# Last layer norm folded into the router of a mixture-of-experts stage; stored rows made by GpSimd and ScalarE, in a 1-core decoder-layer kernel

**Profile.** The page is one execution under the profiler, slowest core; times in us unless marked ns, Lnnn a source line. Parts: engine busy times, 40 slices in busy tenths (PEclk is TensorE's granted clock), DMA queues, the critical chain, the costliest instruction groups (busy, mean ns, idle before and its releaser), DMA issues.

```text
span 758.4 us, 17158 instructions
## 1 busy us (share of the span) xinstructions
PE 725.0 (96%) x5856; PEld 654.1 (86%) x5857; DVE 399.6 (53%) x1000; ACT 361.2 (48%) x936; POOL 443.8 (59%) x508
## 2 busy tenths in 40 slices
PE   8999999979999999988999889999999999999996
PEld 4677777859999999987999757999999999999995
DVE  2566777675756544323999994333333333333331
ACT  2344334444766444425999535534344344443441
POOL 6577777776777777775776401354444544545442
PEclk8999999999999999989999999999999999999999
DMA  9334444443333363463998995112222122122221
GB/s 296 106 100 139 133 134 126 137 130 97 92 101 102 103 215 105 138 203 81 250 278 207 309 360 196 29 35 35 38 38 35 35 35 41 35 35 36 40 35 22
DMA packets 75812, 88.29 MB, mean 116 GB/s; under 512 B 11952, under 2 KB 66032, under 8 KB 75632
## 3 DMA queue, kind: packets, MB, share of 16 engines
q0 software_dynamic: 19824, 43.93, 23.6%
q1 hardware_dynamic: 52256, 40.11, 17.9%
q10 hardware_dynamic: 3680, 3.54, 1.4%
HBM read 75.82 MB, written 11.73 MB: 115 GB/s over the span
## 4 chain that ended last, share of the span: by engine, by line
PE 79%; DVE 7%; issue 7%; POOL 5%; ACT 1%; DMA 1%; DVEq 0%; POOLq 0%; ACTq 0%
PE ps L1747 18%; PE ps L1755 18%; PE ps L2053 10%; POOL G L332 5%; PE ps L1031 5%; PE ps L485 4%; PE ps L1287 3%; PE ps L552 2%; PE ps L478 2%; PE ps L526 2%; PE ps L576 1%; PE ps L450 1%; PE ps L1289 1%; PE ps L1707 1%; PE ps L1736 1%
## 5 line engine op out<-in xcount | busy, mean ns | idle before, releaser
L332 POOL DMA_INDIRECT G<-in_rpe,hopi x193 | 188.6, 977 | 63.4 <-issue 53.0
L1812 ACT ACTIVATE G<-ps,U 128x128 f32<-128x128 f32 x312 | 84.6, 382 | 161.4 <-PE ps L1747 161.4
L1747 PEld LDWEIGHTS ps<-G,QT 128*128 128x128 f32 x1248 | 145.3, 192 | 1.9
L1747 PE MATMUL ps<-G,QT 128*128 128x128 f32 x1248 | 145.6, 275 | 0.0
L1755 PE MATMUL ps<-G 128*128 x624 | 141.0, 380 | 0.0
L1755 PEld LDWEIGHTS ps<-G 128*128 128x128 f32 x624 | 115.8, 191 | 13.9
L2053 PE MATMUL ps<-U,PET 128*128 128x128 f32 (+3 forms) x768 | 101.4, 277 | 0.0
L2053 PEld LDWEIGHTS ps<-U,PET 128*128 128x128 f32 x768 | 95.1, 195 | 0.1
L979 DVE COPY PET<-ps 128x512 f32<-128x512 f32 x64 | 44.2, 690 | 89.8 <-PE ps L1031 88.1
L1693 POOL DMA_INDIRECT out<-G,slots x39 | 71.5, 1833 | 24.1 <-issue 24.1
L2096 ACT ACTIVATE PET<-ps 128x512 f32<-128x512 f32 (+1 forms) x63 | 37.4, 593 | 88.7 <-PE ps L1031 85.2
(11 more groups left out here) (241 smaller groups left out, 1231.3 us busy)
## 6 DMA issues: line engine op xcount, KB each, us to landing
G<-run_max SPq DMA_DIRECT2D x16, 512.0 KB, 8.3
U<-in_w SPq DMA_DIRECT2D x16, 512.0 KB, 7.8
G<-in_w SPq DMA_DIRECT2D x8, 1024.0 KB, 12.3
G<-in_rpe,hopi POOLq DMA_INDIRECT x193, 3.0
U<-in_ctx SPq DMA_DIRECT2D x8, 256.0 KB, 2.8
tokens_kept<-X SPq DMA_DIRECT2D x8, 256.0 KB, 2.4
X<-tokens_kept SPq DMA_DIRECT2D x1, 2048.0 KB, 11.2
hidden_rows<-QT ACTq DMA_DIRECT2D x8, 256.0 KB, 7.7
```

The costliest lines, as they stand in the source:

```text
L332: pool.indirect_dma_start(out=dst, out_offset=None, in_=rpe_d, in_offset=bass.IndirectOffsetOnAxis(ap=hopi[:, n:n + 1], axis=0)) \
L1747: mm = pe.matmul(bank(1 + 2 * u + c // 4, 4, P)[:, c % 4], w1c[u][:, k, c], hT[u][:, k, :], start=(k == 0), stop=(k == KC - 1))
L1812: ins = nc.scalar.activation(gel[u][:, c, :], bank(1 + 2 * u + c // 4, 4, P)[:, c % 4], ACT.Gelu, bias=b1c[u][:, c:c + 1])
```

**Timings so far.**

| what | value |
| --- | --- |
| time, median of 3 runs | 760.1 us (759.64 to 760.19) |
| the profiled execution | 760.41 us, its span 758.4 us |
| mean granted clock of TensorE | 0.984 |
| TensorE busy, whole span | 725.0 us (96%) |
| VectorE busy, whole span | 399.6 us (53%) |
| 426 to 444 us: VectorE busy | 7.60 of 8.00, 3.96 of 4.00, 5.36 of 6.00 us |
| 444 to 450 us: TensorE busy, VectorE busy | 3.25 and 5.62 of 6.00 us |
| 450 to 455 us: granted clock | 0.66, where most other stretches have 1.00 |
| 455 to 463 us: TensorE busy | 8.00 of 8.00 us |
| 468 to 758 us (the experts): TensorE busy | 283.04 of 290 us |
| 444 to 454 us: DMA | 381 GB/s, all 40 slices at 9 tenths or more |

**Task.**

```python
x = x + attn(layernorm(x))
x = x + mlstm(layernorm(x), ctx, hops)
h = layernorm(x)                      # "the last layer norm": (x - mean) / std, no gain
normed = layernorm(h) * rn_g + rn_b   # its own mean is 0, its variance known from that of x
logits = normed @ router_w.T + router_b
top_w, top_idx = top_k(logits, 2); top_w = softmax(top_w)
for e in range(8):
    out += combine[..., e] * (gelu(layernorm_e(h) @ w1[e] + b1[e]) @ w2[e] + b2[e])
x = x + out
```

**Patch.**

`hid` is no longer what the router reads. TensorE transposes `X` itself (`turn_rows`) as soon as the residual is in; the router's weights are centred (`router_sums`, `router_centred`), so that the row's mean drops out of the product, and the row's 1/std is applied to the logits by VectorE (`scaled_logits` instead of `add_bias`). The rows for the stores are made by GpSimd (batches 0, 1, 6, 7) and ScalarE (2 to 5, with a bias that GpSimd makes: `negated_shift`), and all stores are issued later: 0 to 4 behind the last `row_inv_std`, 5 to 7 behind the softmax's exponential. The unread products are 4 behind the last router product and 5 (3 before) ahead of the slot products; one in the last unit of the mLSTM is gone.

```diff
 mlstm_gpsimd:
-            third_rows()
+            rows(0)
+            negated_shift(2)
+            rows(1)
+            negated_shift(3)
             pool.wait_ge(fresh, 1)
             weighted(B - 1)
             residual(B - 1)
+            negated_shift(4)
+            negated_shift(5)
+            rows(B - 2)
+            rows(B - 1)
 mlstm_tensor:
-            def turn_hidden(b):
-                pe.wait_ge(hid_r, b + 1)
+            def turn_rows(b):
+                pe.wait_ge(x2_r, b + 1)
...
-                        mm = pe.transpose(bank(b % NZ, KC, 2, P)[:, k, c], hid[b][:, c, k * P:(k + 1) * P], ident)
+                        mm = pe.transpose(bank(b % NZ, KC, 2, P)[:, k, c], X[:, 2 * b + c, k * P:(k + 1) * P], ident)
+            def router_sums():
+                pe.wait_ge(f_w, 1)
+                for i, lhs in enumerate((rnbb, None)):
+                    for k in range(KC):
+                        mm = pe.matmul(bank(6, 2, E)[:, i], ones if lhs is None else lhs[:, k, :],
+                                       rwp[:, k, :] if lhs is None else rwT[:, k, :], start=(k == 0), stop=(k == KC - 1))
+                mm.then_inc(f_rb, 1)
...
                 if u == NUNIT - 1:
                     pe.wait_ge(mk_r, B)
-                    pe.wait_ge(x2_r, 1)
-                    keep_going(1, KEYS)
+                    pe.wait_ge(v1_r, B)
+                    router_sums()
+                    pe.wait_ge(add_r, NUNIT)
+                    for b in range(NZ):
+                        turn_rows(b)
                 values(u)
...
             logits(0)
             logits(1)
+            turn_rows(4)
+            turn_rows(5)
+            pe.wait_ge(fresh, 1)
             logits(2)
+            turn_rows(6)
+            logits(3)
+            logits(4)
+            logits(5)
+            turn_rows(7)
+            logits(6)
+            logits(7)
 mlstm_scalar:
+            def rows(b):
+                act.wait_ge(fnm_r, b - 1)
+                for c in range(2):
+                    ins = nc.scalar.activation(hid[b][:, c, :], X[:, 2 * b + c, :], ACT.Identity, scale=frs[b][:, c:c + 1],
+                                               bias=fnm[b][:, c:c + 1])
+                ins.then_inc(hid_r, 1)
...
+            copy_turned(7)
+            row_inv_std(7)
             store_rows(0)
             store_rows(1)
+            store_rows(2)
+            rows(3)
+            store_rows(3)
+            rows(4)
+            store_rows(4)
+            rows(5)
 mlstm_vector:
-            def hidden_rows(b):
...
-            def add_bias(b):
+            def router_centred():
+                dve.wait_ge(f_rb, 1)
+                nc.vector.tensor_tensor(rbb, bank(6, 2, E)[:, 0], rbb, ALU.add)
+                nc.vector.scalar_tensor_tensor(rwp, bank(6, 2, E)[:, 1].unsqueeze(1).to_broadcast([P, KC, E]), -1.0 / D, rwp,
+                                               ALU.mult, ALU.add).then_inc(f_rs, 1)
+            def scaled_logits(b):
                 dve.wait_ge(frs_r, b + 1)
+                dve.wait_ge(lg_full, b + 1)
+                spacer()
                 for c in range(2):
+                    ins = nc.vector.scalar_tensor_tensor(LG[:, 2 * b + c, :], bank(7 - b % 2, 2, NRP, E)[:, c, 0, :],
+                                                         frs[b][:, c:c + 1], rbb, ALU.mult, ALU.add)
+                ins.then_inc(lg_cp, 1)
 experts_tensor:
+                pe.wait_ge(hT_cp, B)
+                keep_going(4)
                 pe.wait_ge(f_pk, 1)
...
-                keep_going(3)
+                keep_going(5)
 experts_scalar:
                 nc.scalar.activation(M2, M2, ACT.Exp).then_inc(f_ex, 1)
+                last_stores(act, store_rows)        # stores of batches 5, 6, 7 and of the padding rows
                 act.wait_ge(z_st[0], 16 * (B // 2))
 experts_vector:
                 top_two(0, 2)
-                add_bias(4)
+                scaled_logits(5)
                 top_two(2, 4)
-                add_bias(5)
+                moments(B - 1)
+                scaled_logits(6)
+                mean_var(B - 1)
                 top_two(4, 6)
-                add_bias(6)
                 link(top_two(6, 7))
                 link(one_hot_experts(0, T - 2))
-                add_bias(7)
+                scaled_logits(7)
```

More of the change, by code:

```diff
@@ L1086, in build @@
         frs = [cw(2) for _ in range(B)]
+        fnm = [cw(2) for _ in range(B)]
         rwp, LG = cw(KC, E), cw(T, E)
@@ L1093, in build @@
         fresh = sem("fresh")
+        fnm_r, hid_g = sem("fnm_r"), sem("hid_g")
         nrm_r, nsq_r = sem("m_nrm_r"), sem("m_nsq_r")
@@ L1198, in router_weights, with negated_shift @@
                 ins.then_inc(f_w, 1)
-            def third_rows():
-                b = 2
+            def negated_shift(b):
                 pool.wait_ge(frs_r, b + 1)
-                pool.wait_ge(hid_r, b)
+                for c in range(2):
+                    ins = nc.gpsimd.tensor_scalar(fnm[b][:, c:c + 1], fmv[b][:, c, 0:1], frs[b][:, c:c + 1], -1.0,
+                                                  ALU.mult, ALU.mult)
+                ins.then_inc(fnm_r, 1)
+            def rows(b):
+                pool.wait_ge(frs_r, b + 1)
                 for c in range(2):
@@ L1206, in third_rows @@
                                                   frs[b][:, c:c + 1], ALU.subtract, ALU.mult)
-                ins.then_inc(hid_r, 1)
+                ins.then_inc(hid_g, 1)
             never = pool.to_reg(1.0e30)
@@ L1302, in turn_hidden @@
                     for c in range(2):
-                        mm = pe.transpose(bank(b % NZ, KC, 2, P)[:, k, c], hid[b][:, c, k * P:(k + 1) * P], ident)
+                        mm = pe.transpose(bank(b % NZ, KC, 2, P)[:, k, c], X[:, 2 * b + c, k * P:(k + 1) * P], ident)
                 mm.then_inc(hT_full, 1)
+            def router_sums():
[5 more added lines that the diff above has]
+                mm.then_inc(f_rb, 1)
             def logits(b):
                 pe.wait_ge(hT_cp, b + 1)
-                if b == 1:
+                if b == 0:
                     pe.wait_ge(f_rs, 1)
@@ L1337, in mlstm_tensor @@
                     pe.wait_ge(mk_r, B)
-                    pe.wait_ge(x2_r, 1)
-                    keep_going(1, KEYS)
-                values(u)
[L1342 to L1350, removed]
+                    pe.wait_ge(v1_r, B)
[3 more added lines that the diff above has]
+                        turn_rows(b)
+                values(u)
             logits(0)
-            turn_hidden(2)
             logits(1)
+            turn_rows(4)
+            turn_rows(5)
+            pe.wait_ge(fresh, 1)
             logits(2)
[L1355 to L1360, removed]
+            turn_rows(6)
[5 more added lines that the diff above has]
+            logits(7)
         def mlstm_scalar(act, at=None):
@@ L1411, in inv_std, with rows @@
                 nc.scalar.activation(inv[u], inv[u], ACT.Exp, scale=-0.5).then_inc(inv_r, 1)
-            def store_rows(b):
-                act.wait_ge(hid_r, b + 1)
+            def rows(b):
+                act.wait_ge(fnm_r, b - 1)
+                for c in range(2):
+                    ins = nc.scalar.activation(hid[b][:, c, :], X[:, 2 * b + c, :], ACT.Identity, scale=frs[b][:, c:c + 1],
+                                               bias=fnm[b][:, c:c + 1])
+                ins.then_inc(hid_r, 1)
+            def store_rows(b):
+                if b < 2:
+                    act.wait_ge(hid_g, b + 1)
+                elif b < B - 2:
+                    act.wait_ge(hid_r, b - 1)
+                else:
+                    act.wait_ge(hid_g, b - B + 5)
                 act.dma_start(z_dram[b * S:(b + 1) * S].rearrange("(c p) d -> p c d", p=P), hid[b]).then_inc(z_st[2 * b // B], 16)
@@ L1450, in mlstm_scalar @@
                     decay(u + 2)
+            for b in range(NZ):
+                copy_turned(b)
             row_inv_std(0)
@@ L1454, in mlstm_scalar, with last_stores @@
             row_inv_std(2)
-            copy_turned(0)
+            row_inv_std(3)
             inv_std(B - 1)
+            copy_turned(4)
+            row_inv_std(4)
+            copy_turned(5)
+            act.wait_ge(fresh, 1)
+            row_inv_std(5)
+            copy_turned(6)
+            rows(2)
+            row_inv_std(6)
+            copy_turned(7)
+            row_inv_std(7)
             store_rows(0)
-            row_inv_std(3)
-            copy_turned(1)
             store_rows(1)
[L1461 to L1469, removed]
+            store_rows(2)
[4 more added lines that the diff above has]
+            rows(5)
+            return store_rows
+        def last_stores(act, store_rows):
+            store_rows(B - 3)
+            store_rows(B - 2)
+            store_rows(B - 1)
             act.dma_start(z_dram[B * S:B * S + P], hid[B - 1][:, 0]).then_inc(z_st[1], 16)
@@ L1528, in mean_var @@
                 ins.then_inc(fmv_r, 1)
-            def hidden_rows(b):
```

(40 more changed lines are left out.)

**Effect.** The edit cost 0.95% of the run time.

The changed kernel takes 766.81 us, the median of 10 runs (765.39 to 769.81), against 760.04 us of the kernel before (10 runs, 758.04 to 761.02). The ratio is 1.0095, 95% interval 1.008 to 1.011: it is 6.8 us slower, where 1.3 us less was forecast. The profiled execution took 765.22 us, its span 763.0 us, its mean granted clock 0.980 (0.984 before).

A forecast was written before the change was run, and what follows sets the result against it. VectorE was taken to set the pace of the hand-over, then the stores to hold the one-hot blocks; slot products ending at 461 us instead of 462.2 gave a 1.2 us gain. Predicted 758.8 us, range 757.0 to 761.0 us.

The forecast's parts named there:

- VectorE sets the pace; the picks come 2.5 to 3 us earlier.: Hand-over from 427 us: VectorE, busy until the expert picks at 449.2 us, sheds 7.1 us of row operations; picks 2.5 to 3 us earlier.
- the late residual: Ahead of the router: the last residual comes about 1 us later, behind GpSimd's rows of batches 0 and 1.
- The exponential behind ScalarE's rows takes back 0.8 us.: Softmax on ScalarE, behind the rows of batch 5: takes back about 0.8 us, so one-hot blocks could start near 450.5 us.
- The one-hot blocks meet the stores, and start when batches 0 to 3 have landed.: ScalarE's one-hot blocks: stores start about 443 us, batches 0 to 3 land near 451.5 to 452; blocks run 452.6 to 460.4.
- the way named to a slower kernel: Last stores, issued about 450 us, land near 458; last products end at 463.3 us, 1 us later than before; time 761.2 us.
- TensorE needs about 0.9 us more and ends at 461 us; the unread products stay under this, five of them end near 452.: Slot products end about 0.9 us after ScalarE's blocks, at 461 us instead of 462.2; five unread products end near 452.
- The 1.2 us of gain: End of the slot products: 461 us instead of 462.2, so 1.2 us won; 2 to 3 us if the stores land early.

**Why the prediction was wrong: TensorE's clock was left out of the sum.**

The forecast was 758.8 us (757.0 to 761.0); measured were 766.8 us against 760.0 us. Main cause: TensorE stood still for 3.2 us ahead of the 64 slot products (those of the one-hot matrices), its clock fell to half, and these products and the six unread ones behind them took 8.3 us more than before. Step by step, with points counted from a common point, the last product of scores and decays (424.69 us before, 422.67 us after), where the traces are compared:

- **"VectorE sets the pace; the picks come 2.5 to 3 us earlier."** Right in kind, too small: they came 4.7 us earlier. The 14 row operations (7.1 us) went, and the 16 scaled logits that replaced the bias took 2.8 us instead of 1.3. About 2 us had been set aside for the late residual and for waits; the last residual did come 1.0 us later, but TensorE waited only 0.6 us for it, and VectorE 1.0 us in all for logits.
- **"The exponential behind ScalarE's rows takes back 0.8 us."** VectorE waited 1.44 us for it. It cost nothing, as the one-hot blocks were held by the stores.
- **"The one-hot blocks meet the stores, and start when batches 0 to 3 have landed."** Right. ScalarE waited 4.96 us and started 27.5 us after the common point, which is 452.2 us when counted in the trace of before. That this met the forecast is in part luck: the first stores left earlier than forecast (441.3 us so counted, not 443), and the fourth, which ended the wait, took 8.2 us instead of 7.7. The last rows had landed by 31.4 us after it (456.1 us so counted), so the way named to a slower kernel, stores landing near 458 us, did not happen in this trace. It was closer than it looks: in three other traced runs with the same stores and other numbers of unread products they landed 32.5 to 33.1 us after it, and ScalarE waited 0.8 to 1.7 us a second time. ScalarE's blocks took 7.8 us, as forecast, and ended 0.4 us earlier than before.
- **"TensorE needs about 0.9 us more and ends at 461 us; the unread products stay under this, five of them end near 452."** This step failed. The five ran at full clock and ended at 448.1 us, which is 450.1 us when counted in the trace of before, not 452, and then nothing was left for TensorE until the stores had landed and VectorE had written the first planes (the other operand of the slot products), at 451.3 us. The sum had no term for the clock at all. Near 452.0 us the granted clock went from 1.00 to 0.50. The 64 slot products took 13.46 us instead of 7.34, the six unread ones 7.37 instead of 5.19. Less the 1.5 us by which they started earlier, that is 6.8 us more, which is the measured difference. The 1.2 us of gain were too much even without this: in an execution of the changed kernel with nine unread products instead of five, which kept full clock, the slot products started 1.2 us earlier than before (28.8 us after the common point) and ended only 0.5 us earlier (37.0 instead of 37.5), as they had to wait for planes on the way. The 0.9 us put between the last one-hot block and the last slot product was also too small: it was 1.8 us in the trace of before (460.40 to 462.17) and 1.6 us in this one.

That it is the clock, and neither the late stores nor the new router, was shown from both sides. The kernel before the change, with one unread product instead of three and nothing else altered, took 767.0 us against 760.2: its slot products started at the same 454.7 us and took 13.9 us. The changed kernel with twelve unread products instead of five took 761.1 us, in runs between 760.6 and 764.9 us, although its stores were at least as late and the twelve products themselves delayed the slot products by 2.7 us. With the one-hot blocks freed from the wait for the stores (the stores reading `X` instead, so that the experts compute on other rows), which also closes the still stretch, it took 759.5 us. The late stores have a part in the chain: the wait for them is what left TensorE without work. In the changed kernel's trace they cost nothing by themselves against the kernel before, since the blocks still started 0.4 us earlier than there. They do take the gain away: with the wait gone the slot products ended 34.2 us after the common point, and 37.0 us with the wait and the clock held.

The profile of before had the warning in it: the stretch 450 to 455 us with a granted clock of 0.66. In it the three unread products took 4.4 us at mostly half clock, and the clock was back at 454.6 us, where the slot products began. They were not mere filling: the clock came back while they ran, in time in which TensorE would have waited anyway. The change moved VectorE's part ahead by more than the stores could follow, and so the end of the unread products, which had been right ahead of the slot products, came to lie 3.2 us ahead of them.

The Trainium skill, "TensorE: Matmul & The Clock Gate", section "HAM oscillation — how this bites in real kernels", describes a like chain: a wait for DMA leaves TensorE idle, and the next burst of products starts at half rate. The traces here agree in part. In the kernel before with one unread product the clock fell near 449.4 us, while TensorE waited, and the next product started at 0.50. In the changed kernel TensorE waited 3.2 us for planes that were held by the stores, but the next products ran for 0.7 us at full clock before it fell to 0.50.

What stays open: with nine unread products, whose end and the first inputs coincide in the traced execution, that one took 756.5 us with the hand-over at full clock and four took 764.0 to 767.1 us with mean clocks that speak for 14 to 19 us more at half speed. With twelve ahead, or with nine ahead and three among the slot products, 23 of 24 executions took 760.0 to 764.1 us and one 764.9 us. At what point the clock fell in the four is not known; one candidate, not shown, is a still stretch among the slot products when the last stores land late. And 3.4 us of the 756.5 us were won ahead of the common point, where the change does nothing.

**What to carry to other kernels.**

Products that nothing reads belong in the sum with the stretch that they bridge: when the work ahead of them is made faster, ask when their last one ends and when the first real product can start, and whether a DMA lies between the two. Look in the profile of before for a stretch whose granted clock is under 1 and ask what brings it back. Move such products together with the wait that they cover, with room for its spread: here nine gave 756.5 us once and 764.0 us or more four times, and twelve stayed at or below 763.4 us in eleven executions of twelve. Count the gain at full clock too: 4.7 us won on VectorE became 0.5 us at the end of the slot products.

**What the runs showed of the hardware.**

- The half clock lasted through 13.5 us of slot products that followed each other without a gap (busy 2.00 of 2.00 us in every whole stretch), and was back about 4 us into the unread products behind them, near 469.0 us. In the kernel before with one unread product it lasted through 13.9 us of them. In the hand-over of four traces (before, with one unread product before, the changed kernel, the changed kernel with the unread products of before) it came back five times, each time while unread products ran (near 454.6, 473.2, 469.0, 447.9 and 468.4 us), and never during slot products.
- The moment of the fall varies against the still stretch: in the kernel before it was about 451.2 us, 1.8 us after TensorE had gone back to work; in the changed kernel about 452.0 us, 0.7 us after; in the kernel before with one unread product about 449.4 us, 0.4 us ahead of the return to work.
- Still stretches of 2.25 us (the kernel before) to 3.5 us (the changed kernel with the unread products of before) were followed by a fall.
- The fraction of a span spent at half clock varied from one execution to the next of the same program: mean clocks 0.973 to 0.982 in the changed kernel, with times of 763.8 to 769.8 us over twelve executions, the ten of the median and two beside them.
- It varied outside the hand-over as well: between 10 and 20 us the granted clock was 1.00 in one trace (nine unread products) and 0.54 to 0.83 in the seven others.
